# Vision-tower kernel on eight cores: one loop for the six steps of the matrix inverse, and a new order of work around it

**Trace summary.** One profiled execution on the slowest core, in us unless ns is written; L12 is line 12 of the kernel. 1 busy time (PEld: TensorE's weight loads), 2 busy tenths in 40 slices (PEclk: granted clock), 3 DMA queues, 4 the chain that ended last, 5 costly groups with the idle time before them and its releaser, 6 DMA issues. The chain is left out here.

```text
span 198.5 us, 6331 instructions; the slowest of 8 cores (191.1 to 198.5 us)
## 1 busy us (share of the span) xinstructions
PE 178.6 (90%) x2700; PEld 154.7 (78%) x2700; DVE 96.1 (48%) x339; ACT 73.8 (37%) x201; POOL 48.6 (24%) x97
## 2 busy tenths in 40 slices
PE   7786999999999999996699987999966899999992
PEld 6365997978797676785699977977855899999981
DVE  0043165783958829676347535581254343333321
ACT  2000447245374385020223431813447523333321
POOL 8052132242322303324346425200040000000000
PEclk9997599999999999999969999755899999999999
DMA  5999999991000000000000028943000000000000
GB/s 100 249 270 318 272 250 325 291 334 43 0 2 0 3 0 0 7 3 3 3 0 0 0 59 218 377 156 148 3 0 5 0 3 2 3 0 3 3 0 23
DMA packets 8029, 17.25 MB, mean 87 GB/s; under 512 B 1724, under 2 KB 4296, under 8 KB 8008
## 3 DMA queue, kind: packets, MB, share of 16 engines
q1 hardware_dynamic: 7892, 16.90, 28.8%
q10 hardware_dynamic: 116, 0.06, 0.1%
HBM read 16.84 MB, written 0.11 MB: 85 GB/s over the span
## 5 line engine op out<-in xcount | busy, mean ns | idle before, releaser
L975 ACT ACTIVATE ht_sb<-ps,b1t_sb 128x148 f32<-128x148 f32 x48 | 15.7, 381 | 20.2 <-PE ps L797 17.1
L1216 DVE TENSOR_TENSOR ht_sb<-ht_sb,cb_sb 128x148 f32<-128x148 f32 x48 | 13.4, 312 | 20.0 <-ACT ht_sb L975 19.7
L797 PE MATMUL ps<-xm_sb,w1t_sb 64*128 64x148 f32 x288 | 20.7, 292 | 1.6 <-ACT ht_sb L975 1.6
L797 PEld LDWEIGHTS ps<-xm_sb,w1t_sb 64*128 64x128 f32 x288 | 18.7, 187 | 3.2 <-ACT ht_sb L975 1.8
L813 PE MATMUL ps<-ht_sb,w2t_sb 128*64 128x148 f32 x288 | 19.9, 291 | 0.0
L515 PE MATMUL ps<-wtok_sb,pt_oth_sb 128*126 128x192 f32 x96 | 17.8, 336 | 2.2 <-DMA pt_oth_sb<-pat_oth 2.2
L1281 POOL TENSOR_TENSOR v_sb<-x_sb,cst_sb 128x228 f32<-128x228 f32 x24 | 14.5, 626 | 19.3 <-PE ps L648 19.1
L813 PEld LDWEIGHTS ps<-ht_sb,w2t_sb 128*64 128x64 f32 x288 | 17.9, 137 | 0.9 <-issue 0.9
L515 PEld LDWEIGHTS ps<-wtok_sb,pt_oth_sb 128*126 128x126 f32 x96 | 16.2, 194 | 2.7 <-DMA pt_oth_sb<-pat_oth 2.6
L1247 POOL TENSOR_TENSOR ex_sb<-ex_sb,rz_sb 114x304 f32<-114x304 f32 (+1 forms) x18 | 11.5, 639 | 26.1 <-DVE rz_sb L1039 26.1
L851 ACT ACTIVATE x_sb<-ps 128x228 f32<-128x228 f32 x24 | 8.7, 361 | 21.5 <-PE ps L648 20.5
(11 more groups left out here) (161 smaller groups left out, 286.1 us busy)
## 6 DMA issues: line engine op xcount, KB each, us to landing
w1t_sb<-w SPq DMA_DIRECT2D x8, 576.0 KB, 11.3
w2t_sb<-w SPq DMA_DIRECT2D x8, 576.0 KB, 5.4
pt_oth_sb<-pat_oth SPq DMA_DIRECT2D x8, 378.0 KB, 9.7
wqk_sb<-wqk SPq DMA_DIRECT2D x4, 192.0 KB, 8.3
wtok_sb<-w_tok SPq DMA_DIRECT2D x3, 192.0 KB, 3.7
pickt_sb<-pick SPq DMA_DIRECT2D x1, 512.0 KB
wv_sb<-wv SPq DMA_DIRECT2D x4, 72.0 KB
wproj_sb<-wproj SPq DMA_DIRECT2D x1, 288.0 KB
```

The source lines that it names most:

```text
L797: last = mm(h_bank[hidden_bank(j + i)][:, 0:MC], w1t[rows, e, f // 2, c, :], xm[rows, c, :], start=(c == 0), stop=(c == KC - 1))
L975: nc.scalar.activation(ht[:, j % RING, :], h_bank[hidden_bank(j)][:, 0:MC], ACT.Gelu, bias=b1t[:, e, f:f + 1])\
L1216: VE.tensor_tensor(ht[:, j % RING, :], ht[:, j % RING, :], cb[:, j // FC, :], ALU.mult).then_inc(hc_done, 1)
```

**Timings so far.**

| | before |
|---|---|
| time, median of 3 runs | 200.29 us (199.01 to 201.76) |
| profiled execution: its time / span of its slowest core (core 7) | 200.34 us / 198.5 us |
| span of the 8 cores | 191.1 to 198.5 us |
| mean granted TensorE clock of the 8 cores | 0.940 to 0.973 |
| busy on core 7: PE, DVE, ACT, POOL | 178.6, 96.1, 73.8, 48.6 us |
| PE busy in 20 to 84 us (front), core 7 | 63.25 of 64.00 us |
| PE busy in 84 to 104 us (start of the inverse), core 7 | 15.84 of 20.00 us, clock 0.91 |
| PE busy in 128 to 142 us (attention of the block), core 7 | 14.00 of 14.00 us, clock 0.55 |

**Reference program.**

```python
h = patches @ W + b + pos                        # 37 tokens of 192 features, 32 images
x = pad(layernorm(h))                            # landmark attention, 12 heads; 64 landmarks, one token each
q, k, v = heads(x @ w_qkv.T)
attn2 = softmax(q_landmarks @ k_landmarks.T)     # attn1 and attn3 are the same matrix here
z = attn2.T / (max(col_sums) * max(row_sums))    # the two maxima run over all 32 images and 12 heads
for _ in range(6):
    xz = attn2 @ z
    z = 0.25 * z @ (13 * I - xz @ (15 * I - xz @ (7 * I - xz)))
h = h + (attn1 @ (z @ (attn3 @ v))) @ w_proj.T + b_proj
# then a block with softmax attention and a mixture of 8 experts, 2 used per token
y = h + attention(layernorm(h)) @ out_proj.T + out_proj_b
out = y + sum_e combine[e] * (gelu(ln2(y) @ w1[e] + b1[e]) @ w2[e] + b2[e])
```

**Patch.** The column sums of two batches go to the two halves of the rows of a PSUM bank instead of to one bank's own rows, all in the same columns. The end of the front has another order: the transposes of the own images use other banks, the clearing of the inverse's banks moves into the front (and two clearings fall away), and the products U of three images with V come ahead of the last sums, their copies on ScalarE. The inverse runs both tiles in step, in one loop of six passes without the branch hint. In the chain the folding of the value bias into the projection bias comes two steps later, each tile's second root (`rsu`) comes after the first roots of both tiles, and of each tile's two attention copies one goes to VectorE. The numbers of idle matmuls change, and there are new ones in the front (`W8`) and in the experts (`GELU_FILL`). The diff, cut:

```diff
 
 WARM_UP = 7
-FILL = {(0, 3): 11, (0, 9): 8}
+FILL = {(0, 3): 2, (1, 3): 2, (0, 9): 7, (1, 9): 1, (1, 12): 3}
+GELU_FILL = 6
+
 
 LATE = [(0, 11), (1, 11), (1, 12)]
 EPS = 1e-5
...
 UNIT0 = [sum(BATCH_UNITS[:b]) for b in range(len(BATCHES))]
 OWN_UNITS = OWN * NU
 
-SUM_ROWS = HU * len(BATCHES)
+PAIRS = len(BATCHES) // NG
+SUM_ROWS = 64 + HU * PAIRS
 SUM_COLS = max(BATCH_UNITS) * S
-FIRST_SUM, LAST_SUM = 0, len(BATCHES) - 1
 
 C_ID = 0
...
         ps = ctx.enter_context(nc.psum_tensor("ps", [128, 8, 512], F32))
         bank = [ps[:, i, :] for i in range(8)]
         emb_bank, qk_bank, tr_bank, sc_bank, cs_bank = bank[0:2], bank[2:4], bank[4], bank[5:7], bank[7]
-        at_bank = tr_bank, emb_bank[1]
-
-        U_ORDER = [OWN - 1, *range(OWN - 1)]
-        u_bank = [qk_bank[0], qk_bank[1], sc_bank[1], cs_bank]
-
-        inv_bank = [bank[0], bank[1], bank[4], bank[5]]
-        spread_max = bank[6]
+        at_bank = [tr_bank, emb_bank[1], tr_bank, tr_bank]
+
+        u_bank = [sc_bank[0], sc_bank[1], qk_bank[1], cs_bank]
+
+        inv_bank = [bank[0], bank[1], bank[4], qk_bank[0]]
+        spread_max = bank[4][:, 256:512]
         chain_bank = [bank[0:4], bank[4:8]]
 
         def at2_bank(t, s):
...
 
-        PE_ORDER = ("E0 E1 E2 T0 E3 T1 Q0 T2 E4 T3 S0 Q1 E5 M0 M1 S1 T4 E6 S2 T5 M2 M3 Q2 E7 M4 M5 S3 T6 E8 S4 T7 M6 M7 "
-                    "Q3 E9 S5 T8 M8 M9 S6 T9 M10 M11 Q4 A0 M12 A1 M13 S7 A2 A3 V0 S8 V1 G0 G1 M14 M15 M16 M17 G2 G3").split()
+        PE_ORDER = ("E0 E1 E2 T0 W8 E3 T1 Q0 T2 E4 T3 S0 Q1 E5 S1 T4 E6 S2 T5 M0 Q2 M1 E7 S3 T6 E8 S4 T7 M2 "
+                    "Q3 M3 E9 S5 T8 S6 T9 M4 Q4 C0 C1 C2 A0 A1 M5 S7 A2 S8 G0 G1 C3 V0 A3 V1 M6 M7 G2 G3 U0 U1 U2 M8").split()
 
         DVE_ORDER = ("F0 F1 B0 F2 B1 F3 B2 B3 F4 S0 S1 B4 N0 N1 F5 S2 S3 B5 N2 N3 F6 S4 S5 B6 N4 N5 F7 S6 S7 B7 N6 N7 F8 S8 S9 "
-                     "B8 N8 N9 F9 S10 S11 B9 N10 N11 S12 S13 A0 N12 N13 S14 S15 N14 N15 S16 S17 N16 N17 G0 G1").split()
-
-        ACT_ORDER = ("T0 T1 Q0 T2 T3 X0 X1 Q1 T4 X2 X3 T5 X4 X5 Q2 T6 X6 X7 T7 X8 X9 Q3 T8 X10 X11 T9 X12 X13 Q4 A0 A1 X14 X15 "
-                     "A2 A3 V0 X16 X17 V1").split()
+                     "B8 N8 N9 F9 S10 S11 B9 N10 S12 S13 N11 A0 N12 N13 S14 S15 N14 S16 S17 G0 G1 N15 N16 N17").split()
+
+        ACT_ORDER = ("T0 T1 Q0 T2 T3 X0 X1 Q1 T4 X2 X3 T5 X4 X5 Q2 T6 X6 X7 T7 X8 X9 Q3 T8 X10 X11 T9 X12 X13 Q4 A0 X14 A1 "
+                     "X15 X16 A2 X17 V0 A3 V1 U0 U1 U2").split()
 
         POOL_ORDER = "R2 R3 R4 C0 N0 N1 R5 N2 N3 R6 N4 N5 R7 N6 N7 R8 N8 N9 R9 N10 N11 N12 N13 N14 N15 N16 N17".split()
 
-        LAG = 1
-        SEQUENCE = []
-        for k in range(2 * ITERS + LAG):
-            SEQUENCE += [("I", t, k - t * LAG) for t in range(OT) if 0 <= k - t * LAG < 2 * ITERS]
+        SEQUENCE = [("I", t, k) for k in range(2 * ITERS) for t in range(OT)]
         for k in range(11):
             SEQUENCE += [("C", 0, k), ("C", 1, k)]
 
...
                                   kt[:, g, key_image(img + i), :, :].rearrange("p k n -> p (k n)"), start=True, stop=True)
                     last.then_inc(sc_ps, 1)
 
-            def sums(b):
-
-                pe.wait_ge(en_done, b + 1)
-                n = BATCH_UNITS[b]
-                mm(cs_bank[0:SUM_ROWS, 0:n * S], sel[b], ex[:, UNIT0[b]:UNIT0[b] + n, :].rearrange("p u n -> p (u n)"),
-                   start=(b == FIRST_SUM), stop=(b == LAST_SUM)).then_inc(cs_ps, 1)
+            def sums(pair):
+
+                pe.wait_ge(en_done, NG * (pair + 1))
+                for g, rows in enumerate(HALF_ROWS):
+                    b = NG * pair + g
+                    n = BATCH_UNITS[b]
+                    mm(cs_bank[rows, 0:n * S], sel[pair], ex[:, UNIT0[b]:UNIT0[b] + n, :].rearrange("p u n -> p (u n)"),
+                       start=(pair == 0), stop=(pair == PAIRS - 1)).then_inc(cs_ps, 1)
+
+            def clear_inverse(s):
+
+                if s == 0:
+                    pe.wait_ge(h_done, TILES)
+                if s == 2:
+                    pe.wait_ge(xt_sb, TILES)
+                if s == 3:
+                    pe.wait_ge(qk_sb, QK_PIECES * len(CHUNKS))
+                clear(inv_bank[s])
 
             def own_at(s):
 
                 pe.wait_ge(an_done, 2)
-                if s == 0:
-
-                    pe.wait_ge(xt_sb, TILES)
-                    pe.wait_ge(h_done, TILES)
-                elif s >= 2:
-                    pe.wait_ge(at_sb, s - 1)
+                if s >= 2:
+
+                    pe.wait_ge(at_sb, s if s == OWN - 1 else 1)
                 for t in range(NU):
-                    last = tr(at_bank[s % 2][0:S, t * R:(t + 1) * R], an[:, s, t, :], R)
+                    last = tr(at_bank[s][0:S, t * R:(t + 1) * R], an[:, s, t, :], R)
                 last.then_inc(at_ps, 1)
 
             def own_v(half):
                 if half == 0:
                     pe.wait_ge(attn1_in, ATTN1_IN)
-
-                    pe.wait_ge(qk_sb, QK_PIECES * len(CHUNKS))
                 for i in range(PER):
                     s = half * PER + i
                     dst = qk_bank[half][0:S, i * D:(i + 1) * D]
...
                     last = mm(emb_bank[s % 2][rows, p * S:(p + 1) * S], at[:, s, h, :], at[:, s, h, :], start=True, stop=True)
                 last.then_inc(gram_ps, 1)
 
-            def own_u(i):
-                s = U_ORDER[i]
-                if i == 0:
-
-                    pe.wait_ge(v_sb, OT)
+            def own_u(s):
+                if s < 2:
+
+                    pe.wait_ge(sub_done, len(BATCHES) - 1 + s)
+                if s % PER == 0:
+                    pe.wait_ge(v_sb, s // PER + 1)
                 for h in range(H):
                     p, rows = h // 2, slice(h % 2 * 64, h % 2 * 64 + S)
-                    last = mm(u_bank[i][rows, p * DH:(p + 1) * DH], at[:, s, h, :], vs[:, s, h * DH:(h + 1) * DH],
+                    last = mm(u_bank[s][rows, p * DH:(p + 1) * DH], at[:, s, h, :], vs[:, s, h * DH:(h + 1) * DH],
                               start=True, stop=True)
                 last.then_inc(u_ps, 1)
 
-            run(PE_ORDER, {"E": embed, "T": turn, "Q": qk, "S": scores, "M": sums, "A": own_at, "G": own_gram, "V": own_v})
-
-
-            pe.wait_ge(at_sb, OWN)
-            clear(inv_bank[2])
-            pe.wait_ge(sub_done, len(BATCHES))
-            clear(inv_bank[3])
+            run(PE_ORDER, {"W": lambda n: keep_busy(cs_bank, n), "E": embed, "T": turn, "Q": qk, "S": scores, "M": sums, "A": own_at, "G": own_gram, "V": own_v,
+                           "C": clear_inverse, "U": own_u})
+
+
             pe.wait_ge(diag_done, 2)
             mm(spread_max[:, 0:2 * R], ones[0:R, :], diag[:, :, :].rearrange("p a n -> p (a n)"), start=True, stop=True)\
                 .then_inc(spread_ps, 1)
 
-            for i in range(2):
-                own_u(i)
+            own_u(OWN - 1)
 
             def taken(sem_, n):
 
...
                 C = chain_bank[t]
                 tok = slice(t * OR, (t + 1) * OR)
                 images = range(t * PER, (t + 1) * PER)
-                if k == 0 and t == 0:
-
-                    pe.wait_ge(u_sb, 2 * OWN)
-                    pe.wait_ge(attn2_in, ATTN2_IN)
-                    for g in range(HG):
-                        last = mm(bank[2][0:OR, 0:D], bv[:, g, :], wproj[1][:, g, :], start=(g == 0), stop=(g == HG - 1))
-                    last.then_inc(bias_ps, 1)
                 if k == 0:
 
                     pe.wait_ge(u_sb, 2 * OWN)
...
                 if k == 1:
                     pe.wait_ge(nt_sb, t + 1)
                     project(nt, 0, t, C[1][0:OR, 0:D]).then_inc(proj_ps, 1)
+                if k == 1 and t == 1:
+                    pe.wait_ge(attn2_in, ATTN2_IN)
+                    for g in range(HG):
+                        last = mm(C[2][0:OR, 0:D], bv[:, g, :], wproj[1][:, g, :], start=(g == 0), stop=(g == HG - 1))
+                    last.then_inc(bias_ps, 1)
                 if k == 3:
                     pe.wait_ge(xn2_done, t + 1)
                     features(t, C[0]).then_inc(x2_ps, 1)
...
                     e, f = j // FC, j % FC
                     if j == 0:
                         pe.wait_ge(w1_in, 16 * E)
+                    if j == 4:
+                        keep_busy(y_bank, GELU_FILL)
                     if j == FIRST_BLOCK + 4:
 
                         pe.wait_ge(cb_sb0, 1)
...
                             if c == KC - 1:
                                 last.then_inc(down_done, 1)
 
-            def both(step, t):
-                for s in images_of(t):
-                    step(s)
-
-            both(square, 0)
-            own_u(2)
-            both(multiply, 0)
-            both(square, 1)
-            own_u(3)
-            with nc.Fori(1, ITERS, 1, engines=[pe.engine], hint_back_edge=True):
-                both(square, 0)
-                both(multiply, 1)
-                both(multiply, 0)
-                both(square, 1)
-            both(multiply, 1)
```

(91 more changed lines are left out.)

**Outcome.** Change in run time: -7.4%.

The kernel after takes 185.42 us (median of 4 runs, 185.05 to 185.96) against 201.02 us (median of 4 runs, 199.01 to 202.73) for the kernel before. The ratio of after to before is then 0.926, 95% interval 0.917 to 0.934. The profiled execution took 185.74 us, its slowest core spans 183.9 us (core 7), and the eight cores lie at 179.4 to 183.9 us with a granted clock of 0.957 to 0.990.

The account below looks back on a forecast made before the run. TensorE was to bound up to 84 us, engine handovers with TensorE's clock to 150 us, then TensorE again in the experts. Savings of 4, 0.8, 2 and 1.9 (8.7 us), less about 1, gave 192.5 us, range 187 to 200.

Parts of the forecast that it names:

- The column sums: End of the front: paired sums take about 4.4 us instead of 10.4 us busy; of the 6 us, 4 were counted.
- The inverse: "Issue" waits of 0.82 and 1.39 us while code runs for the first time; one copy has less: 2 us saved.
- the clock is open either way: TensorE's clock: core 7 had 0.55 for 14 us, others 0.73 to 1.00, slowest core counts; no gain counted.
- Roots and bias: Chain: bias matmuls (1.13 us) and one second root (0.23 and 0.56 us, 0.07 between) leave the path: 1.9 us saved.
- The loss of 1 us: New idle matmuls and the entry of the inverse's loop give back about 1 us.
- The clearing matmuls: Ahead of the spread of the maxima: 1.04 us of clearing leaves the path, 0.8 us saved.
- the rival at 207 us by a back edge without its hint: Inverse: five returns cost two 1.39 us gaps each, 14 us; its gain gone. Slower by over 2%: chance 0.14.

**Why the prediction was wrong.**

The forecast was 192.5 us, 187 to 200, as a sum of four savings (8.7 us) and one loss (1 us). The kernel took 185.42 us. The direction was right, and the size was half: 14.9 us where about 8 were forecast. The step that failed is the last one, "the clock is open either way", which put the gain of the clock in the chain at zero.

By stage, in the median core of the 8: up to the end of the inverse the forecast was 6.8 us (column sums, clearing, inverse) and the measured saving 6.8 us (2.9 up to the spread of the maxima, 0.6 lost between it and the first square, 4.5 in the inverse). Roots and bias were 1.9 us in both. What the sum lacked lies behind: 4.2 us by the clock and 1.0 us in the stage after it. The loss of 1 us did not come in full. The agreement of 6.8 with 6.8 is partly luck, as the parts below show.

**The clock in the chain: forecast 0, measured 4.2 us.** This is the largest piece that the sum lacked. In the kernel before, TensorE is idle for a quarter of the 4 us in which both tiles' layer norms are worked out, and then runs the QK, score, V and transpose matmuls at 1.2 GHz, on 6 of 8 cores: 13.0 us in the median core for work that takes 8.8 us at 2.4 GHz. After the change it takes 8.8 us on all cores. With the roots, the bias matmuls and the idle matmuls put back together, and the new inverse kept, the 13.0 us and the 6 of 8 cores came back and the kernel took 192.06 us. With the inverse put back alone the stretch stayed at 8.8 us. The price lay open in the rows: two cores of the kernel before did not fall there and needed 8.8 us. The prediction read the clock as chance, because the cores differed. For a single core that is right as far as the traces show: all eight had about the same idle time ahead (1.1 to 1.2 us), the two that did not fall as well. What it left out is that the change shortens this idle time for every core, to 0.6 us, and so changes how many cores fall. The Trainium skill, "TensorE: Matmul & The Clock Gate", section "Loop structure matters more than you think", says that "Whether your matmuls stay warm is determined by your loop nest", that is, by how densely they follow one another; the traces agree (no core fell behind 0.6 us of idle time, all 8 behind 2.5 us), and here the order of steps within one stage decided it, together with the idle matmuls.

**Two moves that only work together.** With the old idle matmuls alone the kernel took 189.09 us, with the old place of roots and bias alone 196.15 us, with both old 192.06 us. Eleven idle matmuls in one block help the old order, where there is a long wait to fill, and cost 1.4 us in the new order, where they hold up the first tile. Two and two of them, one pair ahead of each tile's transposes, suffice in the new order and leave TensorE busy for only 1.76 of 4.00 us in the old one. All idle matmuls, those of the later stages too, were changed at once, and roots and bias as well, so the share of each is not known.

**The column sums: forecast 4, measured 4.6 us.** The forecast took 6 us off their busy time, by the pace of the experts' second matmul, and gave 2 us back to VectorE and GpSimd. With the sums one at a time the kernel took 190.02 us, and the front ended 4.7 us later. The pairs save less busy time (9.8 to 6.1 us), and nothing is given back. So the pace taken from the experts was too fast and the deduction was not needed; that the two errors cancel is luck. The Trainium skill, "TensorE: Matmul & The Clock Gate", section "The mechanism" of its part on row/col tiling, has it that matmuls which use different tiles of the array run at the same time; the traces agree, with nearly unchanged records of 399 to 412 ns that are busy for 6.1 us in all.

**The clearing matmuls: forecast 0.8; the wait they stood in is 0.9 us shorter, but not for free.** From the last column sum to the spread of the maxima it was 1.8 us (82.91 to 84.72 us) and is 0.9 (78.44 to 79.35), now all of it a wait for VectorE. The clearing itself is not saved: 8 records of it stand at 15 to 90 us in both kernels (busy 2.3 and 2.0 us). The products U of three images were moved ahead of the last sums, 1.47 us, and that may be most of why the kernel with single sums reached the spread 1.8 us later than the kernel before (83.7 against 81.9 us). Much the same time is missing from the inverse, where two of them stood: 29.6 us before, 27.8 us with only the order of the inverse put back. That these two are one thing is argued from the rows and was not run.

**The inverse: forecast 2, measured 4.5 us in the median core.** 2.4 of them are the second copy of the code, which runs for the first time: with one step written out ahead of the same loop, the inverse took 27.5 us instead of 25.1, the kernel 188.38 us, and a gap of 0.79 to 1.71 us marked "issue" stood in the loop's first pass on every core, at the same matmul. This is the term as forecast, though it comes as gaps and lower clock together. The kernel before had more of such idle time than the two gaps that the forecast was read from; on core 7 a third lies between them (TensorE, timeline of the kernel before):

```profile
93.91 1.69 PE L648 MATMUL ps<-w_sb,v_sb 64*38 64x38 f32 x81 [1.06 <-issue]
```

Running both tiles in step adds 0.3 in the median core, less than the cores differ among themselves, and about 1.8 are the U products, as argued above. With the whole inverse put back the kernel took 190.77 us, 5.3 more than after and 2.4 more than with one step written out. The median core shows less of this than the time does, because the slowest core counts: there the clock fell a second time in the inverse (0.87 and 0.70 in the two stretches of 4 us from 92 us on), and the inverse took 29.5 us, against 25.3 us on the slowest core of the kernel after.

**The roots and the bias: forecast 1.9, measured 1.9 us** (7.3 to 5.4 us; 7.4 with them put back).

**The stage from there to the experts: forecast 0, measured 1.0 us** (10.8 to 9.8 us). With roots, bias and idle matmuls put back it takes 10.5 us. The attention copy that went to VectorE was not put back alone, so its part is open.

**The loss of 1 us for new idle matmuls and the loop's entry, and the rival at 207 us by a back edge without its hint.** The new idle matmuls cost nothing on balance: with the old ones the kernel took 3.7 us more. From the spread of the maxima to the first square it takes 0.6 us more than before in the median core (1.9 to 2.5 us): 2.4 to 2.5 us on the five cores whose clock fell ahead of it or with it, 2.0 to 2.1 us on the other three. The rival did not come: each pass behind the first takes 3.9 us, and no idle time stands where the loop goes back. Its 207 us are the forecast plus 14 us; with the gain in the inverse gone as well they would have been about 208.5 us. It took the gaps for something that every jump costs; they belong to the first run of the code.

The main cause of the outcome, then, is not one change but three of about the same size: paired column sums (4.6 us with them alone put back), one copy of the inverse's code with both tiles in step (5.3 us), and the chain's order with idle matmuls to fit it (6.6 us, of which 4.2 is the clock in the median core). They add up to 16.5 us against 14.9 measured, and to 14.8 us if each is taken by its ratio to the kernel before that ran beside it (4.6, 4.9 and 5.3 us). The first two the forecast had, at 6 us together; the clock in the third it put at nothing.

**What to carry to other kernels.**

Where the granted clock falls to 0.50 in a stage with TensorE always busy, price the stage at both levels from the cores that fell and those that did not, and look at the stretch just ahead of it: making that stretch 2 us shorter, with idle matmuls to fit, was worth another 4. Put idle matmuls where each wait is, a few at a time, and place them anew whenever the order of work changes; one block in the wrong place cost 1.4 us by itself. Count a written-out first step as code that pays for its first run twice (2.4 us here). And when parts of a sum come from different stages, compare them stage by stage with the result: terms that hit can hide errors that cancel.

**What the runs showed of the hardware.**

- A difference of 1.9 us in TensorE's idle time just ahead (2.5 against 0.6 us) decided whether all 8 cores ran the next 13 to 15 us at 1.2 GHz or none did. In between, with 0.8 and 1.2 us, 2 and 6 of 8 cores fell, though the idle time was the same on all cores of a run.
- TensorE met gaps of 0.8 to 1.7 us marked "issue" on all 8 cores when a second copy of the same code ran for the first time, in the middle of rows of equal matmuls. A loop of 96 matmuls (384 records of matmul and weight load) then repeated five times without any, with no hint at its back edge.
- In the kernel after the clock fell on all 8 cores as the inverse begins (0.50 to 0.62 at 80 to 84 us), about the time of the wait of 0.91 us ahead of the spread of the maxima. No gap marked "issue" stands in that first pass. Whether the code comes in time only because the matmuls run at half pace was not tried, but the kernel before points that way: on core 2, where the clock was 0.50 at 88 to 92 us and 0.67 at 92 to 96 us, the same code had gaps of 0.23 and 0.30 us, and on core 7, at full clock, gaps of 0.82, 1.06 and 1.39 us.
